# Mamba layer plus FP4 feed-forward on eight cores: the product of the two dt weights moved behind the convolution, the rows of B made earlier, and the FFN's exponents written to PSUM in two rounds

## The chip, the cores and the metric

The kernel runs on the 8 cores of one Trainium2 chip. Every core works on two of the sixteen sequences (512 tokens) and holds all weights; the cores don't talk to each other. The metric is the device time of the slowest core, in microseconds (us). A time is the median of several executions. Times of single instructions come from one profiled execution, in which every core was recorded.

## The reference

Per token of 128 channels `x`: a layer norm, then the sum of `x`, a Mamba block and a feed-forward network (FFN) with 4-bit quantisation, both on the normalised input.

```python
xz = einsum('bld,ed->ble', x, in_proj_w);  x_in, z = split(xz)
x_in = silu(causal_conv4(x_in, conv_w) + conv_b)            # 256 channels
dbc = einsum('bld,ed->ble', x_in, x_proj_w)                 # 256 | 16 | 16
delta_in, Bp, Cp = dbc[..., :256], dbc[..., 256:272], dbc[..., 272:]
delta = softplus(einsum(delta_in, dt_proj_w) + dt_proj_b)
h = exp(delta * A) * h + delta * B * x_in                   # 16 states, 256 steps
y = sum_s(h * C) + D * x_in;  out = (y * silu(z)) @ out_proj_w.T
# FFN, H=128, I=352: q() rounds blocks of 16 to the FP4 grid
gate, up = q(x) @ q(w_gate).T, q(x) @ q(w_up).T
ffn = q(silu(gate) * up) @ q(w_down).T
```

## The kernel before

One program is written out for five engines, each with its own fixed order of instructions, joined by semaphores. TensorE (PE) multiplies and transposes, VectorE (DVE) scans, ScalarE (ACT) takes exponentials and moves results out of PSUM, GpSimd (POOL) multiplies in SBUF, SyncE (SP) issues most DMAs. What an engine does next is only its own list; a wait that is not met holds all that stands behind it on that engine.

**The front.** DVE normalises `x` when it has landed. PE transposes the weights `dtw_nat` and `in_nat` and the normalised input `xn`; ACT copies what PE transposed into SBUF (`dtwT`, `inT`, `xnT`). The 256 inner channels are two halves. For half 1 PE makes the projection in `misc_ps[1]` and DVE runs the four convolution taps over it (`conv_x`, lines 506 and 511). For half 0 the taps are folded into the weights: ACT scales (line 365), PE transposes (line 767, `turned_taps`), ACT copies `convT` (line 373), and four products (line 773) make the convolved input in `misc_ps[0]`. The two projections that lead to delta are folded into one weight, `deltaT`, by four products `delta_weights(kb, c)` (line 789), three of them ahead of the half-1 projection and the last behind the turn of the taps. ACT then makes `x_in` (lines 387 and 390), PE the rows of B and C (line 823), ACT copies them to `bc_copies` (line 394, `moved["bc"]`), and from there SP stores them to DRAM and spreads them over 128 partitions as `b_rows` by broadcast DMAs. PE makes delta in two halves out of `deltaT`, ACT the softplus (`dt`, lines 396 and 398), then four small products (line 834) put B of the first four states into PSUM banks.

**The loop.** There are 8 groups `n` (two halves, four groups of states each) with 4 scans `j` each, so scan number m = 4n + j runs from 0 to 31, all on DVE (line 564, one after the other). A scan needs `dA`, an exponential by ACT (line 339, `expo(n, j)`), and `dbx` = dt\*x\*B, made by DVE for group 0 and by POOL for the others (line 697). After a group PE turns the states (line 733), ACT copies them (`hT`, line 346), PE sums them over C (line 756). For `n` = 1 to 3 two products `keep_warm` (line 762), whose result nobody reads, stand in PE's list.

**The FFN between the scans.** In group 0 PE makes gate and up, ACT the silu (lines 412 and 415), DVE the product (line 571). PE turns the down weights in group 1 (`turn_down`, line 848), ACT copies them in group 2 (`move_down`, line 404), ahead of `expo(3, 0)`. The hidden layer is quantised on 128x1408 values: POOL divides by the scale (`by_rcp`, line 230; it waits for `turned_down`, as it writes where the down weights lay), DVE takes the exponent behind scan 13 (line 231, `exponent`), `step_up` behind scan 15 (line 234), `step_off` behind scan 17 (line 235), POOL multiplies back (`by_scale`, line 237).

## Time and profile before

| what | us |
|---|---|
| median of 3 runs | 89.82 (89.74 to 89.87) |
| the profiled execution, its own time | 89.64 |
| span of its slowest core (core 3), first to last instruction | 87.9 |
| spans of the eight cores | 84.1 to 87.9 |
| busy on core 3: DVE / PE / ACT / POOL | 72.9 / 72.1 / 58.0 / 57.2 |

Every core has the same list of instructions; they differ in when DMAs land and in the clock that TensorE is granted. What lies outside the slowest span is 89.64 - 87.86 = 1.78 us. A row of the timeline has start and duration, then engine, line, operation, what is written and read, the shape and how many records were merged; a PE row counts two records to an fp32 matmul. In brackets stands idle time and what ended it.

### The profile page before, as it was taken

The numbers are of one execution on the slowest core, as the hardware profiler recorded it, in microseconds if no ns is written. First come the engines' busy times: TensorE is split into PE (matmuls) and PEld (weight loads), VectorE is DVE, ScalarE is ACT, GpSimd is POOL, SyncE is SP. The second block draws the span as 40 slices with busy tenths as digits, with TensorE's granted clock in tenths as the row PEclk, the third lists the DMA queues.
The fourth block names the chain that finished last, engine by engine and source line by source line (L and its number), as shares of the span: only waits on it lengthen the run. The fifth ranks groups of instructions, "written<-read, shape, count | busy, mean of one in ns | idle before, by whom it ended". The sixth has DMA issues, their size and how long they took to land.

```text
span 87.9 us, 1533 instructions; the slowest of 8 cores (84.1 to 87.9 us)
## 1 busy us (share of the span) xinstructions
PE 72.1 (82%) x585; PEld 49.1 (56%) x585; DVE 72.9 (83%) x101; ACT 58.0 (66%) x103; POOL 57.2 (65%) x35
## 2 busy tenths in 40 slices
PE   3945899999998999871999990499499997998970
PEld 2304575533424456661885840486089996996860
DVE  0006994999969999999999889999998949999950
ACT  5002761989369999987689960668399999874000
POOL 6700008231991299499399999999999999945000
PEclk9999999999999999998589999999999999999999
DMA  0989960000158759954996000075000000000004
GB/s 7 176 255 244 340 265 0 0 0 0 30 54 162 267 121 233 240 133 160 380 403 246 24 0 0 0 257 220 0 7 0 0 0 0 7 0 0 0 0 119
DMA packets 6258, 9.56 MB, mean 109 GB/s; under 512 B 1510, under 2 KB 4556, under 8 KB 6124
## 3 DMA queue, kind: packets, MB, share of 16 engines
q1 hardware_dynamic: 5980, 9.22, 34.4%
q10 hardware_dynamic: 272, 0.26, 1.3%
q8 instruction: 4, 0.07, 0.3%
q14 instruction: 2, 0.02, 0.1%
HBM read 8.07 MB, written 1.41 MB: 108 GB/s over the span
## 4 chain that ended last, share of the span: by engine, by line
DMA 30%; DVE 20%; PE 14%; ACT 12%; issue 12%; SPq 6%; POOL 3%; POOLq 0%
DMA b_rows<-bc_rows_dram 15%; DVE hs L564 11%; DMA x_sb<-in_L_attn_x 7%; DMA c_diag_dram<-bc_copies 7%; PE misc_ps L773 5%; ACT dA_ps L339 4%; ACT hT L346 3%; PE dA_ps L789 3%; POOL fp_quotients L230 3%; DVE dbx L580 2%; SPq L291 2%; SPq L302 2%; DMA bc_rows_dram<-bc_copies 2%; PE misc_ps L883 2%; DVE fp_quotients L234 2%
## 5 line engine op out<-in xcount | busy, mean ns | idle before, releaser
L697 POOL TENSOR_TENSOR dbx<-u,b_rows 128x1024 f32<-128x1024 f32 x14 | 36.3, 2619 | 6.3 <-DMA b_rows<-bc_rows_dram 4.9
L564 DVE TENSOR_TENSOR_SCAN hs<-dA_ps,dbx 128x512 f32<-128x512 f32 x30 | 34.8, 1204 | 1.4 <-ACT dA_ps L339 1.4
L339 ACT ACTIVATE dA_ps<-dt,A_col 128x510 f32<-128x510 f32 x30 | 20.7, 700 | 7.7 <-DVE hs L564 7.5
L733 PE MATMUL turn_ps<-ident,hs 128*128 128x128 f32 x112 | 16.9, 296 | 8.1 <-DVE hs L564 7.7
L733 PEld LDWEIGHTS turn_ps<-ident,hs 128*128 128x128 f32 x112 | 14.4, 197 | 12.1 <-DVE hs L564 10.4
L346 ACT COPY hT<-turn_ps 128x512 f32<-128x512 f32 x28 | 15.3, 599 | 1.9 <-PE turn_ps L733 1.5
L230 POOL TENSOR_TENSOR fp_quotients<-fp_values,ffn_scale 128x1120 f32<-128x1120 f32 x1 | 2.1, 2096 | 9.8 <-DVE ffn_scale L228 9.8
L756 PE MATMUL y_ps<-hT,c_diag 128*32 128x128 f32 x224 | 8.0, 291 | 0.0
L756 PEld LDWEIGHTS y_ps<-hT,c_diag 128*32 128x32 f32 x224 | 6.5, 145 | 1.1 <-issue 0.5
L466 DVE BATCH_NORM_STATS2 stats<-x_sb 128x6 f32<-128x128 f32 x4 | 0.9, 280 | 6.9 <-DMA x_sb<-in_L_attn_x 6.9
L762 PE MATMUL misc_ps<-ident 128*128 128x512 f32 x12 | 5.7, 601 | 0.0
L237 POOL TENSOR_TENSOR fp_quotients<-fp_quotients,ffn_scale 128x384 f32<-128x384 f32 (+1 forms) x3 | 3.3, 1096 | 3.3 <-DVE fp_quotients L235 3.3
L779 PE MATMUL misc_ps<-ident 128*128 128x512 f32 x4 | 3.8, 1101 | 1.5 <-POOL ident L663 1.5
L231 DVE TENSOR_SCALAR fp_steps<-fp_quotients 128x1120 int32<-128x1120 int32 (+1 forms) x2 | 4.2, 2076 | 0.8 <-POOL fp_quotients L230 0.8
L351 ACT ACTIVATE rstd<-meanvar 128x4 f32<-128x4 f32 x1 | 0.2, 205 | 6.2 <-DVE meanvar L469 6.2
L235 DVE SCALAR_TENSOR_TENSOR fp_quotients<-fp_steps,fp_quotients 128x384 f32<-128x384 f32 (+2 forms) x3 | 3.7, 1230 | 0.0
L773 PE MATMUL misc_ps<-xnT,convT 128*128 128x512 f32 x8 | 3.6, 592 | 0.0
L773 PE MATMUL misc_ps<-xnT,inT 128*128 128x512 f32 x6 | 3.2, 642 | 0.3 <-DVE dbx L553 0.3
L789 PE MATMUL dA_ps<-dtwT,xp_nat 128*128 128x256 f32 x8 | 3.4, 571 | 0.0
L580 DVE TENSOR_TENSOR dbx<-hs,b_rows 128x512 f32<-128x512 f32 x4 | 3.3, 867 | 0.0
L878 PE MATMUL misc_ps<-downT,hqT 128*128 128x128 f32 (+1 forms) x24 | 3.0, 274 | 0.0
L767 PE MATMUL turn_ps<-ident,dtw_nat 128*128 128x128 f32 x4 | 1.1, 435 | 2.3 <-DMA xp_nat<-in_L_attn_x_proj_w 2.3
(142 smaller groups left out, 130.5 us busy)
## 6 DMA issues: line engine op xcount, KB each, us to landing
b_rows<-bc_rows_dram SPq DMA_DIRECT2D x10, 512.0 KB, 8.8
c_diag_dram<-c_diag SPq DMA_DIRECT2D x1, 1024.0 KB, 4.8
c_diag<-c_diag_dram SPq DMA_DIRECT2D x1, 768.0 KB, 12.4
x_sb<-in_L_attn_x SPq DMA_DIRECT2D x1, 256.0 KB, 6.2
dtw_nat<-in_L_attn_dt_proj_w ACTq DMA_DIRECT2D x1, 256.0 KB, 5.2
xp_nat<-in_L_attn_x_proj_w SPq DMA_DIRECT2D x1, 256.0 KB, 6.3
in_nat<-in_L_attn_in_proj_w SPq DMA_DIRECT2D x1, 256.0 KB, 5.3
c_diag<-c_diag_dram SPq DMA_DIRECT2D x1, 256.0 KB, 6.8
```

The lines of the kernel that those rows point to most:

```text
L230: by_rcp = lambda eng, sc, src, q: eng.tensor_tensor(blk(q), blk(src), wide(sc, 2), ALU.mult)
L231: exponent = lambda eng, q, stp: eng.tensor_scalar(stp.bitcast(I32), q.bitcast(I32), EXP_BITS, STEP_BITS, ALU.bitwise_and, ALU.bitwise_or)
L339: act.activation(cols(dA_bank(m)[:, :]), cols(dt[:, half, :]), ACT.Exp, scale=A_col[:, half, s:s + 1]).then_inc(exp_done, 1)
L346: act.copy(hT[:, n % 2, 4 * q:4 * q + 4, :].rearrange("p o d -> p (o d)"), turn_ps[q % 2][:, :]).then_inc(hT_moved, 1)
L564: dve.tensor_tensor_scan(out=hs[n % 3][:, TOK * j:TOK * j + TOK], data0=dA_bank(m)[:, :], data1=dbx[n % 3][:, j, :], initial=0.0, op0=ALU. ...
L580: dve.tensor_tensor(prod[:, j, :], hs[(STEPS - 1) % 3][:, TOK * j:TOK * j + TOK], c_rows[:, j, :], ALU.mult).then_inc(multiplied, 1)
L697: pool.tensor_tensor(dbx[n % 3][:, 2 * p:2 * p + 2, :], u[:, half, :].unsqueeze(1).broadcast_to([P, 2, TOK]), b_rows[:, SG * sg + 2 * p:SG ...
L733: last = pe.transpose(turn_ps[q % 2][:, o * P:o * P + P], cols[:, 4 * q + o, :], ident[:, :])
L756: last = pe.matmul(y, lhsT=by_off(c_diag[:, sg, :])[:, off, :], rhs=hT[:, n % 2, off, :], start=False, stop=(n in (NSG - 1, STEPS - 2) and ...
L762: pe.matmul(bank_in[:, :], lhsT=ident[:, :], rhs=ident[:, :].unsqueeze(1).broadcast_to([P, TILES, P]), start=True, stop=True)
L773: last = pe.matmul(ps, lhsT=l, rhs=r, start=(k == 0), stop=(k == len(lhs) - 1))
L789: return pe.matmul(dA_ps[0][:, DI * kb:DI * kb + DI], lhsT=xp_nat[:, c, kb * P:kb * P + P], rhs=dtwT[:, c, :], start=(c == 0), stop=(c == 1))
```

## The change

1. **Waits for weights.** `delta_in` and `conv_in` are split into `dtw_in`, `xp_in`, `in_in` and `conv_in`, so that each first use waits for its own DMA.
2. **Fold of the dt weights.** Of the four `delta_weights` one stays ahead of the half-1 projection, one goes behind the products of the convolution, two behind those of the rows of B and C. ACT's copy of `deltaT` and the two `D_diag` go behind the copy `bc_copies`.
3. **Rows of B.** The banks of the four rows are now `y_ps[0], misc_ps[1], y_ps[1], misc_ps[0]`; rows 0 and 1 are made ahead of the delta products, 2 and 3 behind them. The projections of z are taken in the order 1, 0.
4. **Output weights.** `woT` gets a tile of its own. Its two turns leave the front and stand behind `turn_down`; its copy stands in ACT's list behind `move_down`.
5. **Warm products** write `y_ps[1]` and now stand ahead of `turn_down` and of `start_y(1)`.
6. **Exponents.** The two `misc_ps` banks become one tensor. The exponent of the hidden values goes to 704 columns of it (`hid_step`), for one half of the tokens at a time: exponent, `step_up`, `step_off`, twice, each behind one of the scans 13 to 18. POOL's `by_scale` waits for all six.

```diff
-        misc_ps = [bank(f"misc_ps{q}") for q in range(2)]
+        misc_pair = ctx.enter_context(nc.psum_tensor("misc_ps", [P, 1024], F32))
+        misc_ps = [misc_pair[:, 512 * q:512 * q + 512] for q in range(2)]
+        hid_step = misc_pair[:, 0:TILES // 2 * HID]
...
-            return (*y_ps, *misc_ps)[s]
+            return (y_ps[0], misc_ps[1], y_ps[1], misc_ps[0])[s]
...
                 last.then_inc(moved_down, 1)
+                act.wait_ge(turned_wo, 1)
+                act.copy(woT[:, :, :].rearrange("p c n -> p (c n)"), misc_ps[1][:, 0:DI]).then_inc(moved_wo, 1)
...
+            first_round = SG * 3 + 1
+            def round_hid(i):
+                half, what = i // 3, i % 3
+                cols = slice(half * TILES // 2 * HID, (half + 1) * TILES // 2 * HID)
+                if i == 0:
+                    dve.wait_ge(qh_p, 1)
+                dve.wait_ge(qh_v, 5 + i)
+                (exponent, step_up, step_off)[what](dve, H_[2][:, cols], hid_step[:, :]).then_inc(qh_v, 1)
...
-                    pool.wait_ge(qh_v, 8)
+                    pool.wait_ge(qh_v, 11)
...
             pe.wait_ge(moved_dtw, 1)
-            for kb, c in ((0, 0), (0, 1), (1, 0)):
-                delta_weights(kb, c)
+            pe.wait_ge(xp_in, 16)
+            delta_weights(0, 0)
...
+                if 1 <= n <= 3:
+                    if n == 2:
+                        pe.wait_ge(moved_down, 1)
+                    keep_warm(y_ps[1])
                 if n == 1:
                     turn_down()
                 if n == 3:
                     start_y(1)
-                if 1 <= n <= 3:
-                    if n == 2:
-                        pe.wait_ge(moved_down, 1)
-                    keep_warm(misc_ps[1])
```

PE's list in the front, from the fold of the dt weights (`dtwT,xp_nat`) to the rows of B (`bc_copies,ident`). Before:

```order
L789 MATMUL dA_ps<-dtwT,xp_nat 128x256 x3
L773 MATMUL misc_ps<-xnT,inT 128x512
L767 MATMUL y_ps<-ident,tap_nat 128x128 x4
L789 MATMUL dA_ps<-dtwT,xp_nat 128x256
...
L814 MATMUL dA_ps<-ident,wo_nat 128x128 x2
L773 MATMUL misc_ps<-xnT,convT 128x512 x4
L823 MATMUL y_ps<-x_in,bcT 128x512 x2
L773 MATMUL y_ps<-x_in,deltaT 128x512 x2
L773 MATMUL misc_ps<-x_in,deltaT 128x512 x2
L834 MATMUL y_ps<-bc_copies,ident 128x512 x2
L834 MATMUL misc_ps<-bc_copies,ident 128x512 x2
```

and after the change:

```order
L803 MATMUL dA_ps<-dtwT,xp_nat 128x256
L787 MATMUL misc_ps<-xnT,inT 128x512
L781 MATMUL y_ps<-ident,tap_nat 128x128 x4
...
L787 MATMUL misc_ps<-xnT,convT 128x512 x4
L803 MATMUL dA_ps<-dtwT,xp_nat 128x256
L834 MATMUL y_ps<-x_in,bcT 128x512 x2
L803 MATMUL dA_ps<-dtwT,xp_nat 128x256 x2
L842 MATMUL y_ps<-bc_copies,ident 128x512
L842 MATMUL misc_ps<-bc_copies,ident 128x512
L787 MATMUL y_ps<-x_in,deltaT 128x512 x2
L787 MATMUL misc_ps<-x_in,deltaT 128x512 x2
```

Two of the fold's products now stand between the rows of B and C and the delta products, and one between the convolution and the rows.

PE's list at the end of group 1 (`hs` are states to be turned, `fp_quotients` the down weights, `ident` alone the warm products). Before:

```order
L733 MATMUL turn_ps<-ident,hs 128x128 x8
L848 MATMUL y_ps<-ident,fp_quotients 128x128 x2
L848 MATMUL y_ps<-ident,fp_quotients 96x128
L762 MATMUL misc_ps<-ident 128x512 x2
L733 MATMUL turn_ps<-ident,hs 128x128 x8
```

and after the change:

```order
L747 MATMUL turn_ps<-ident,hs 128x128 x8
L776 MATMUL y_ps<-ident 128x512 x2
L870 MATMUL y_ps<-ident,fp_quotients 128x128 x2
L870 MATMUL y_ps<-ident,fp_quotients 96x128
L781 MATMUL misc_ps<-ident,wo_nat 128x128 x2
L747 MATMUL turn_ps<-ident,hs 128x128 x8
```

The warm products have moved ahead of the down weights, and the turns of the output weights stand behind them.

DVE's list in groups 3 and 4, from scan 10 on. Before:

```order
L564 SCALAR_TENSOR_TENSOR hs<-dA_ps,dbx 128x512 x4
L231 TENSOR_SCALAR fp_steps<-fp_quotients 128x1408
L564 SCALAR_TENSOR_TENSOR hs<-dA_ps,dbx 128x512 x2
L234 SCALAR_TENSOR_TENSOR fp_quotients<-fp_steps,fp_quotients 128x1408
L564 SCALAR_TENSOR_TENSOR hs<-dA_ps,dbx 128x512 x2
L235 SCALAR_TENSOR_TENSOR fp_quotients<-fp_steps,fp_quotients 128x1408
```

and after the change:

```order
L574 SCALAR_TENSOR_TENSOR hs<-dA_ps,dbx 128x512 x4
L237 TENSOR_SCALAR misc_ps<-fp_quotients 128x704
L574 SCALAR_TENSOR_TENSOR hs<-dA_ps,dbx 128x512
L240 SCALAR_TENSOR_TENSOR fp_quotients<-misc_ps,fp_quotients 128x704
L574 SCALAR_TENSOR_TENSOR hs<-dA_ps,dbx 128x512
L241 SCALAR_TENSOR_TENSOR fp_quotients<-misc_ps,fp_quotients 128x704
L574 SCALAR_TENSOR_TENSOR hs<-dA_ps,dbx 128x512
L237 TENSOR_SCALAR misc_ps<-fp_quotients 128x704
L574 SCALAR_TENSOR_TENSOR hs<-dA_ps,dbx 128x512
L240 SCALAR_TENSOR_TENSOR fp_quotients<-misc_ps,fp_quotients 128x704
L574 SCALAR_TENSOR_TENSOR hs<-dA_ps,dbx 128x512
L241 SCALAR_TENSOR_TENSOR fp_quotients<-misc_ps,fp_quotients 128x704
```

Three operations on 1408 columns have become six on 704, with a scan between any two.

## Rows read from the trace of the kernel before

**Rows 1.** Span and mean granted TensorE clock of three of the eight cores.
```profile
core 1: 87.1 us, clock 0.937
...
core 3: 87.9 us, clock 0.981
...
core 5: 87.2 us, clock 0.941
```

**Rows 2.** Timeline, PE of core 1, the front: start, duration, engine, line.
```profile
11.59 2.77 PE L789 MATMUL dA_ps<-dtwT,xp_nat 128*128 128x256 f32 x6
14.15 1.32 PE L773 MATMUL misc_ps<-xnT,inT 128*128 128x512 f32 x2
...
16.82 3.60 PE L773 MATMUL misc_ps<-xnT,convT 128*128 128x512 f32 x8
...
25.70 1.13 PE L834 MATMUL y_ps<-bc_copies,ident 32*128 32x512 f32 x4
```

**Rows 3.** Timeline, ACT of core 1, from the front to group 0.
```profile
17.84 0.37 ACT L377 COPY bcT<-dA_ps 128x256 f32<-128x256 f32 x1
...
25.80 0.69 ACT L398 ACTIVATE dt<-misc_ps,small_T 128x512 f32<-128x512 f32 x1 [1.03 <-PE misc_ps L773]
...
31.99 1.09 ACT L412 ACTIVATE silu_z<-misc_ps 128x512 f32<-128x512 f32 x2
```

**Rows 4.** Timeline, DVE of core 1, group 0 and group 1.
```profile
36.93 2.33 DVE L564 TENSOR_TENSOR_SCAN hs<-dA_ps,dbx 128x512 f32<-128x512 f32 x2
39.18 0.87 DVE L597 TENSOR_REDUCE misc_ps<-fp_values 128x44 f32<-128x704 f32 x1
39.96 2.33 DVE L564 TENSOR_TENSOR_SCAN hs<-dA_ps,dbx 128x512 f32<-128x512 f32 x2
```

**Rows 5.** Timeline, PE of core 1, group 1.
```profile
46.83 0.49 PE L848 MATMUL y_ps<-ident,fp_quotients 128*128 128x128 f32 x3
47.16 1.88 PE L762 MATMUL misc_ps<-ident 128*128 128x512 f32 x4
48.87 1.08 PE L733 MATMUL turn_ps<-ident,hs 128*128 128x128 f32 x8
```

**Rows 6.** Timeline, ACT of core 1, between groups 2 and 3.
```profile
47.54 0.61 ACT L404 COPY downT<-y_ps 128x128 f32<-128x128 f32 x3
48.01 1.45 ACT L339 ACTIVATE dA_ps<-dt,A_col 128x510 f32<-128x510 f32 x2
```

**Rows 7.** Timeline, DVE of core 1, groups 2 to 4 (scans 10 to 13 first).
```profile
46.40 4.69 DVE L564 TENSOR_TENSOR_SCAN hs<-dA_ps,dbx 128x512 f32<-128x512 f32 x4
51.01 2.17 DVE L231 TENSOR_SCALAR fp_steps<-fp_quotients 128x1408 int32<-128x1408 int32 x1
53.10 2.33 DVE L564 TENSOR_TENSOR_SCAN hs<-dA_ps,dbx 128x512 f32<-128x512 f32 x2
55.34 1.60 DVE L234 SCALAR_TENSOR_TENSOR fp_quotients<-fp_steps,fp_quotients 128x1408 f32<-128x1408 f32 x1
```

**Rows 8.** Timeline, PE of core 7, group 1: the down weights.
```profile
43.38 0.49 PE L848 MATMUL y_ps<-ident,fp_quotients 128*128 128x128 f32 x3
```

**Rows 9.** Timeline, DVE of core 7 (scans 10 to 13, then the exponent).
```profile
44.29 4.55 DVE L564 TENSOR_TENSOR_SCAN hs<-dA_ps,dbx 128x512 f32<-128x512 f32 x4
48.77 1.40 DVE L231 TENSOR_SCALAR fp_steps<-fp_quotients 128x1408 int32<-128x1408 int32 x1
```

**Rows 10.** Timeline of core 3: DVE behind scan 13.
```profile
50.87 3.02 DVE L231 TENSOR_SCALAR fp_steps<-fp_quotients 128x1408 int32<-128x1408 int32 x1 [0.76 <-POOL fp_quotients L230]
```

**Rows 11.** Timeline, POOL of core 3, groups 4 and 5.
```profile
50.80 12.84 POOL L697 TENSOR_TENSOR dbx<-u,b_rows 128x1024 f32<-128x1024 f32 x4
```

**Rows 12.** Busy time by stretch; the column after POOL is the granted clock. Core 1.
```profile
8.00:14.70 6.70, 6.16 (x18) 4.39 (x19) 5.69 (x21) 3.59 (x11) 0.31 (x1) 0.50 0.70 242
...
42.10:45.40 3.30, 3.06 (x32) 2.64 (x36) 3.27 (x5) 2.33 (x4) 3.30 (x2) 0.50 0.94 387
```

**Rows 13.** The same for core 7.
```profile
41.00:44.00 3.00, 3.00 (x48) 2.61 (x47) 3.00 (x4) 2.23 (x4) 2.73 (x2) 1.00 0.75 307
```

More of the change, by code:

```diff
@@ L378, in _ @@
                      .broadcast_to([P, HALVES, SG, 2 * STATES])).then_inc(moved_bcT, 1)
-            act.copy(small_T[:, :], dA_ps[1][:, 0:4 * STATES + 3 * HALVES + DI]).then_inc(moved_small, 1)
-            act.wait_ge(turned_delta, 1)
-            act.copy(deltaT[:, :, :].rearrange("p c e -> p (c e)"), dA_ps[0][:, :]).then_inc(moved_deltaT, 1)
+            act.copy(small_T[:, :], dA_ps[1][:, 0:4 * STATES + 3 * HALVES]).then_inc(moved_small, 1)
             act.wait_ge(moved_small, 1)
-            for d in range(HALVES):
-                last = act.activation(D_diag[:, d, :], ident[:, :], ACT.Copy, scale=D_col[:, d:d + 1])
-            last.then_inc(D_ready, 1)
             act.wait_ge(conv_step, TAPS)
@@ L394, in _ @@
             act.copy(bc_copies[:, :], y_ps[0][:, :]).then_inc(moved["bc"], 1)
+            act.wait_ge(turned_delta, 1)
+            act.copy(deltaT[:, :, :].rearrange("p c e -> p (c e)"), dA_ps[0][:, :]).then_inc(moved_deltaT, 1)
+            for d in range(HALVES):
+                last = act.activation(D_diag[:, d, :], ident[:, :], ACT.Copy, scale=D_col[:, d:d + 1])
+            last.then_inc(D_ready, 1)
             act.wait_ge(made["delta"], 1)
@@ L829, in _ @@
                         [x_in[:, k, :] for k in range(HALVES)]).then_inc(made["delta"], 1)
-            for s in range(SG):
-                pe.wait_ge(*((moved["bc"], 1), (dt_done, 1), (dt_done, 2), (conv_step, TAPS))[s])
-                rows = slice(2 * STATES * s, 2 * STATES * (s + 1))
-                pe.matmul(b_bank(s)[:, :], lhsT=ident[rows, 2 * STATES * s + s:2 * STATES * s + s + 1].broadcast_to([2 * STATES, P]),
-                          rhs=bc_copies[rows, :], start=True, stop=True).then_inc(b_made, 1)
+            pe.wait_ge(dt_done, 1)
+            b_over(2)
+            pe.wait_ge(dt_done, 2)
+            b_over(3)
             def turn_gate_up(m):
@@ L849, in turn_down @@
                 last.then_inc(turned_down, 1)
+                pe.wait_ge(hid_done, TILES)
+                turn(misc_ps[1], [wo_nat[:, d * P:d * P + P] for d in range(HALVES)]).then_inc(turned_wo, 1)
             turn_gate_up(0)
@@ L853, in _ @@
             turn(turn_ps[0], [qx[:, t * P:t * P + P] for t in range(TILES)]).then_inc(made["xqT"], 1)
[L854 to L855 removed]
+            for half in (1, 0):
+                pe.wait_ge(dbx_first, (4, 2)[half])
                 product(misc_ps[half][:, :], [inT[:, (1 + half) * P:(2 + half) * P]], [plain]).then_inc(made["z"], 1)
```

67 lines of the change are left out of this document (36 added, 31 removed).

## Prediction, made blind

> **What bounds the kernel now.** I read the spans first, then DVE's timeline, then the lists that feed it. No core waits for another, so the time is the slowest core's: 87.9 us for core 3, 87.2 and 87.1 for cores 5 and 1 [rows 1]; the fastest is 84.1. The profiled execution took 89.64 us, 1.78 more than core 3's 87.86, and the median of the runs is 89.82, so 0.18 above the profile. I work the sum out on core 1, which has no odd wait, and then carry it to cores 5, 3 and 7.
>
> From scan 0 on DVE is busy nearly without a gap, so whatever makes it later moves the end one for one. The reader is to see three places where it has no reserve. First, the start of group 1: scan 4 begins at 36.93 [rows 4], right behind the products with up. That chain comes from ACT: dt of half 1 starts at 25.80 after 1.03 us of waiting for PE [rows 3], and from there ACT is busy without a pause (table loads, exponentials) to the silu of z at 31.99 [rows 3], which frees the bank for the gate products, then up, then DVE. Second, scan 12: ACT's list has the copies of the down weights ahead of its exponential. On core 1 PE ends the down weights at 47.32, ACT copies at 47.54 and starts the exponential at 48.01 [rows 5, 6], which lasts some 0.7 (two in 1.45), so scan 12 can start at about 48.76; DVE has nothing else to do then. Third, the FFN's three operations behind scans 13, 15 and 17: 51.01 to 53.10 for the exponent, and 1.60 for `step_up` [rows 7]; `step_off` is of the same length.
>
> **Front: what the convolution gains.** A pass of 128x512 takes 0.43 us at TensorE's upper level: eight in 3.60, of which the last 0.59 is its own length [rows 2]. Six passes of the fold, 128x256, took (2.77-0.63)/5 = 0.43 each, twice what columns cost in the other row, because the clock there was at its lower level, 1.2 GHz: the stretch from 8.00 to 14.70 has a granted clock of 0.50 [rows 12]. Two passes stay, four leave: 1.7 us. But the half-1 projection, now at 12.44 instead of 14.15, still runs at the lower level and takes 2 x 0.86 = 1.7 where its two passes ended their issue 1.16 behind 14.15 [rows 2]. It ends 1.1 us sooner, and the turns of the taps, ACT's copy and the convolution products follow: 15.7 instead of 16.82. The two turns of the output weights and one fold product no longer stand ahead of them. Gain 1.1 us.
>
> **Front: what dt pays.** Behind the convolution PE had the rows of B and C and then eight delta passes. Now it has two fold passes (0.43: at 2.4 GHz a 128x256 pass costs half of 0.43), the rows (4 x 0.43 = 1.72), four fold passes (0.86), two banks of B (1.13 for a pair with its tail, so 0.9 [rows 2]; ACT's copy of `deltaT` runs beside them and ends with them), and the eight delta passes (3.44) with a last tail of 0.16: 7.5 us. Before it was 25.8, where dt starts, less 20.3, where the last convolution pass makes room (16.82 + 3.60 less its overlap of 0.16): 5.5 [rows 2, 3]. dt of half 1 pays 2.0 and has gained 1.1: 0.9 later on core 1, perhaps 0.7 where the clock rises a little sooner. I take **0.8 later**. The rows of B and C leave about 1.1 us sooner, which DVE's first four products feel (their banks 0 and 1 are ready beforehand), so scan 0 comes at about the same time (0.2 sooner to 0.3 later). But ACT's chain from dt is without a pause, so silu, gate, up and with them scan 4 come 0.8 later. Edits with no cost of their own: the split waits for weights (on the late cores the layer norm, not a weight, releases the turns), the other bank order, the smaller copy `small_T`, and D's diagonals, which run while PE makes delta.
>
> **Group 1 to 3: the warm products.** They move ahead of the down weights. Four passes cost 48.87 - 47.16 = 1.71 us [rows 5]. Behind PE's turns stand three readers: ACT's copies, POOL's `by_rcp`, PE's next group. ACT cannot pass them: it now waits 1.71 longer, then copies the down weights, then `woT` as well, 128x256, for which a copy of that shape took 0.37 [rows 3], 0.27 when the next follows at once; I take 0.3. The exponential of scan 12 is thus **2.0 later**, and scan 12 with it. That holds where scan 12 had no reserve, as on core 1, with the clock at 0.50 from 42.10 to 45.40 while PE turns group 1 [rows 12]. On core 7 the clock was 1.00 there [rows 13]; the down weights ended at 43.87 and scan 12 started at 46.54 (44.29 and two scans of 1.13) [rows 8, 9], 2.67 later instead of 1.44. There 1.2 of the 2.0 are hidden, and 0.8 remain. `by_rcp` ends 2.8 behind the down weights and the exponent comes 4.0 behind them (1.44 + 0.3 and two scans), so it does not wait; DVE loses nothing more.
>
> **Exponents.** Six operations on 704 columns, each touching PSUM. The nearest row is the reduction of 704 columns from SBUF into PSUM: 39.18 to the next scan at 39.96, so 0.78 [rows 4]. Bounds: half of `step_up`, 0.75, below; 0.9 above. I take 0.79, six are 4.7. Before: on core 1 2.09 + 1.52 + 1.52 = 5.1 [rows 7], so **0.4 less**. On core 7 the exponent took 1.31 between scans [rows 9], so 4.35 before and 0.4 more now. On core 3 it came 0.76 late behind POOL and took 3.02 [rows 10]: 6.8 before, 2.1 less now. The long exponents end when a POOL operation ends: on core 3 POOL started its product at 50.80, and four of them took 12.84, 3.2 each against 2.35 elsewhere [rows 10, 11]. So DVE and POOL shut each other out. The Trainium skill, SBUF — State Buffer, section "Who interferes with whom", has this as an exclusive lock on a shared pair of ports, which a DVE operation with at most one SBUF input outside the two-port modes does not take; by it the six new ones never wait. Against the change speaks VectorE: DVE Perf Modes, section "Why PSUM operands drop a tier": fp32 with a PSUM operand runs at one element a cycle, so the exponent loses its double rate. As an estimate, the first takes some 1.3 off the 5.1 of core 1 and the second puts 0.8 back. POOL gets its 3.4 us back but waits for the last of the six, which comes one scan later; it still reaches `by_scale` ahead of need.
>
> **The sum.** Core 1: 87.1 + 0.8 + 2.0 - 0.4 = 89.5. Core 5 has the same waits: 87.2 + 2.4 = 89.6. Core 3: 87.9 + 0.8 + 2.0 - 2.1 = 88.6. Core 7: 84.1 + 0.8 + 0.8 + 0.4 = 86.1. The slowest is then 89.6, plus 1.78 outside: **91.4 us**, against 89.64 of the profile and 89.82 of the median. The forecast's own range is 90.5 to 92.4.
>
> **Rivals.**
> (a) *The late core gets it back.* If the slowest core of the timed runs is one of core 3's kind (rows of B late, DVE waiting for POOL), the earlier rows and the missing lock repay the stall there: 88.6 + 1.78 = 90.4. For it: core 3 was the slowest. Against: the others then pass it.
> (b) *Faster: TensorE at its upper level over the front.* At 2.4 GHz the half-1 projection and the turns of the taps take half, the convolution gains some 2.6 instead of 1.1, and dt comes 0.6 sooner instead of 0.8 later; with the upper level in group 1 too the stall is 0.8. 87.2 - 0.6 + 0.8 - 0.4 = 87.0, with 1.78 88.8. It decides when the front gains over 2.4 us. Against it: the change makes no more work for PE there, and cores 1 and 5 had 0.50 for nearly seven microseconds [rows 12].
> (c) *PSUM exponents wait for POOL after all.* Each of the two would wait for a product of 2.35 as the old one did, 1.0 to 1.5 more each: 93.5.
> (d) *Nothing measurable.* The stall at scan 12 is half as long and (a) holds: 89.6 to 90.0.
>
> **Chances.** Forecast 0.66, (a) 0.13, (b) 0.10, (c) 0.05, (d) 0.06. A measurement of this kernel can tell about 0.2% from no change. Faster by more than that: (b) and a little of (d), 0.12; within 0.2%: 0.04; slower: 0.84. The range for 8 times in 10 reaches from (d)'s low end, 89.7, to the forecast's upper bounds (dt 1.3 later, six operations of 0.9), 92.6; it leaves out (b), (c).
>
> **What would show it.** Right: DVE's scan 12 begins behind an idle stretch of 1.5 to 2.5 us that ACT ends; ACT's wait ahead of the down copies grows by 1.7; dt of half 1 starts later, while `bc_copies` is sooner; six DVE operations of about 0.87 each, none waiting; POOL's products all near 2.35. Wrong: no idle time at scan 12 (the down weights reached ACT in time), a dt that is not later, a granted clock of 1.00 through the front of the slow cores, or exponents above 1.2 us.

## The result, and the profile after

| what | before | after |
|---|---|---|
| median, us | 89.78 (6 runs, 89.09 to 92.51) | 93.10 (6 runs, 91.59 to 94.42) |
| ratio of the times, 95% interval | | 1.0318 (1.0218 to 1.0419) |
| the profiled execution, us | 89.64 | 92.81 |
| span of its slowest core | 87.86 (core 3) | 91.03 (core 5) |

The changed kernel is 3.2% slower. The direction was forecast, the size was not: 91.4 was the forecast, and 93.1 lies 0.5 above the top of the range, 92.6. Some executions are slow ones, which all ratios and intervals leave out (after the change three of six; the other three have a mean of 92.44, just inside the range), while medians and means of spans take them all. What lies outside the slowest span is 92.81 - 91.03 = 1.78, as before, so everything is in the spans. The answer to [rows 1], spans and mean granted TensorE clock after the change:

```profile
core 1: 88.0 us, clock 0.961
...
core 5: 91.0 us, clock 0.904
core 6: 87.8 us, clock 0.961
```

**The front of core 1**, timeline of PE, against [rows 2]. The turn of in_nat (the weights of the projection) starts at 9.48 before and at 9.49 after, so the two can be laid side by side:

```profile
11.04 1.06 PE L803 MATMUL dA_ps<-dtwT,xp_nat 128*128 128x256 f32 x2
12.02 2.07 PE L787 MATMUL misc_ps<-xnT,inT 128*128 128x512 f32 x2
...
15.62 3.70 PE L787 MATMUL misc_ps<-xnT,convT 128*128 128x512 f32 x8 [0.29 <-ACT convT L380]
19.16 0.59 PE L803 MATMUL dA_ps<-dtwT,xp_nat 128*128 128x256 f32 x2
19.59 1.88 PE L834 MATMUL y_ps<-x_in,bcT 128*128 128x512 f32 x4
21.31 1.03 PE L803 MATMUL dA_ps<-dtwT,xp_nat 128*128 128x256 f32 x4
22.27 0.69 PE L842 MATMUL y_ps<-bc_copies,ident 32*128 32x512 f32 x1
...
23.32 1.98 PE L787 MATMUL y_ps<-x_in,deltaT 128*128 128x512 f32 x4
```

The convolution starts at 15.62 instead of 16.82, 1.2 sooner (1.1 forecast). The size is partly luck: the turn of `xn` came 0.36 sooner, and the turns of the taps took 0.99 (13.89 to 14.88) where they had taken 0.43, since the lower clock now reached into them; the prediction had neither. Behind the convolution come two fold passes, the rows of B and C, four fold passes, two banks of B, and only at 23.32 the delta products. ACT's side, against [rows 3]:

```profile
21.51 0.59 ACT L396 COPY bc_copies<-y_ps 128x512 f32<-128x512 f32 x1 [0.16 <-PE y_ps L834]
22.37 0.59 ACT L398 COPY deltaT<-dA_ps 128x512 f32<-128x512 f32 x1 [0.28 <-PE dA_ps L803]
...
27.06 0.69 ACT L405 ACTIVATE dt<-misc_ps,small_T 128x512 f32<-128x512 f32 x1 [1.03 <-PE misc_ps L787]
...
33.25 1.09 ACT L421 ACTIVATE silu_z<-misc_ps 128x512 f32<-128x512 f32 x2
```

dt of half 1 starts at 27.06 against 25.80, and the silu of z at 33.25 against 31.99: both 1.26 later, and scan 4 too (38.19 against 36.93). So ACT's chain behind dt passes a delay on whole. The rows of B and C leave 0.95 sooner (21.51 against 22.46).

**The front of the slowest core.** Core 5, PE's timeline, and below it the windows of the same core (the column after POOL is the granted clock):

```profile
9.19 0.90 PE L781 MATMUL y_ps<-ident,in_nat 128*128 128x128 f32 x3 [3.36 <-DMA in_nat<-in_L_attn_in_proj_w]
...
15.33 5.51 PE L787 MATMUL misc_ps<-xnT,convT 128*128 128x512 f32 x8 [0.26 <-ACT convT L380]
```

```profile
8.00:15.00 7.00, 5.81 (x18) 3.67 (x18) 4.65 (x9) 2.79 (x9) 1.45 (x1) 0.55 0.62 218
15.00:19.00 4.00, 3.74 (x7) 1.61 (x6) 4.00 (x8) 2.77 (x5) 1.70 (x2) 0.50 0.00 0
```

Here PE had been idle for 3.36 us ahead of in_nat's turn, and the clock stood at 1.2 GHz until 19.0. The eight convolution passes took 5.51 us instead of 3.70; they had begun 0.3 sooner than on core 1, so x_in, dt and scan 4 came 1.5 later than there. Against core 5 of the kernel before, scan 4 is 2.8 later (39.70 for 36.90). In the profile before, the eight passes took 3.60 on all eight cores.

**Groups 1 to 3**, core 2, against [rows 5 to 7]. PE, ACT and DVE:

```profile
48.32 1.93 PE L776 MATMUL y_ps<-ident 128*128 128x512 f32 x4
50.09 0.49 PE L870 MATMUL y_ps<-ident,fp_quotients 128*128 128x128 f32 x3
50.42 0.38 PE L781 MATMUL misc_ps<-ident,wo_nat 128*128 128x128 f32 x2
```

```profile
50.62 0.59 ACT L411 COPY downT<-y_ps 128x128 f32<-128x128 f32 x3 [1.47 <-PE y_ps L870]
51.09 0.39 ACT L414 COPY woT<-misc_ps 128x256 f32<-128x256 f32 x1
51.36 1.33 ACT L345 ACTIVATE dA_ps<-dt,A_col 128x510 f32<-128x510 f32 x2
```

```profile
52.10 2.34 DVE L574 TENSOR_TENSOR_SCAN hs<-dA_ps,dbx 128x512 f32<-128x512 f32 x2 [2.03 <-ACT dA_ps L345]
54.36 0.87 DVE L237 TENSOR_SCALAR misc_ps<-fp_quotients 128x704 int32<-128x704 int32 x1
55.14 1.21 DVE L574 TENSOR_TENSOR_SCAN hs<-dA_ps,dbx 128x512 f32<-128x512 f32 x1
56.26 0.87 DVE L240 SCALAR_TENSOR_TENSOR fp_quotients<-misc_ps,fp_quotients 128x704 f32<-128x704 f32 x1
```

The warm products stand first; ACT waits 1.47 for the down weights, copies two weights, and scan 12 finds DVE idle for 2.03. Six cores show 1.89 to 2.03 of this, the same six that had a lower clock in group 1; cores 1 and 6 show 0.48; before, core 2 had 0.24 there. The six new operations push the next scan by 0.78 each (54.36 to 55.14) and none has an idle stretch ahead of it.

The page's costliest groups, of the slowest core, say the same from GpSimd's side: 2377 ns a product against 2619 before, so the stretched ones of [rows 11] are gone.

```profile
L574 DVE TENSOR_TENSOR_SCAN hs<-dA_ps,dbx 128x512 f32<-128x512 f32 x30 | 35.2, 1207 | 3.7 <-ACT dA_ps L345 3.7
L711 POOL TENSOR_TENSOR dbx<-u,b_rows 128x1024 f32<-128x1024 f32 x14 | 32.9, 2377 | 6.9 <-DMA b_rows<-bc_rows_dram 6.9
```

One gain was not foreseen. DVE of core 1 near the end, the product with C behind scan 29, first before and then after the change:

```profile
76.26 2.04 DVE L580 TENSOR_TENSOR dbx<-hs,b_rows 128x512 f32<-128x512 f32 x2
```

```profile
77.58 1.27 DVE L590 TENSOR_TENSOR dbx<-hs,b_rows 128x512 f32<-128x512 f32 x2
```

Before, GpSimd's product of silu(z) with the rows of C ended at 77.16, after this product of DVE had begun; now at 77.53, as it begins. Scans 28 to 31 take 6.06 instead of 6.5 us.

### The profile page after: what moved, and what is told of

Read it like the earlier page. It is cut to its first block, busy times and chain, and to the rows that moved or that the text cites. A ratio compares the mean times of both kernels' runs of the same rounds, so it can differ in the third digit from the quotient of the medians.

```text
span 91.0 us, 1543 instructions; the slowest of 8 cores (87.8 to 91.0 us)
## 1 busy us (share of the span) xinstructions
PE 76.2 (84%) x585; PEld 51.4 (57%) x585; DVE 71.6 (79%) x104; ACT 58.2 (64%) x104; POOL 53.4 (59%) x35
## 4 chain that ended last, share of the span: by engine, by line
PE 52%; ACT 18%; DVE 13%; DMA 8%; issue 5%; SPq 1%
PE misc_ps L787 13%; PE turn_ps L747 10%; DVE hs L574 10%; DMA in_nat<-in_L_attn_in_proj_w 8%; PE y_ps L770 6%; ACT dA_ps L345 5%; PE y_ps L776 4%; ACT hT L352 3%; PE dA_ps L803 2%; PE misc_ps L907 2%; PE y_ps L787 2%; PE y_ps L781 2%; PE y_ps L834 2%; PE misc_ps L902 1%; ACT L418 1%
## 5 line engine op out<-in xcount | busy, mean ns | idle before, releaser
L711 POOL TENSOR_TENSOR dbx<-u,b_rows 128x1024 f32<-128x1024 f32 x14 | 32.9, 2377 | 6.9 <-DMA b_rows<-bc_rows_dram 6.9
L770 PE MATMUL y_ps<-hT,c_diag 128*32 128x128 f32 x224 | 9.2, 318 | 0.0
L787 PE MATMUL misc_ps<-xnT,convT 128*128 128x512 f32 x8 | 5.5, 853 | 0.3 <-ACT convT L380 0.3
L776 PE MATMUL y_ps<-ident 128*128 128x512 f32 x12 | 5.6, 593 | 0.0
L793 PE MATMUL misc_ps<-ident 128*128 128x512 f32 x4 | 3.8, 1101 | 1.5 <-POOL ident L677 1.5
L236 POOL TENSOR_TENSOR fp_quotients<-fp_values,qh_scale 128x1408 f32<-128x1408 f32 x1 | 2.6, 2593 | 3.8 <-PE y_ps L870 3.8
L787 PE MATMUL misc_ps<-xnT,inT 128*128 128x512 f32 x6 | 4.0, 775 | 0.0
L243 POOL TENSOR_TENSOR fp_quotients<-fp_quotients,qh_scale 128x1408 f32<-128x1408 f32 x1 | 2.6, 2601 | 2.2 <-DVE fp_quotients L241 2.2
L787 PEld LDWEIGHTS misc_ps<-xnT,convT 128*128 128x128 f32 x8 | 2.1, 281 | 2.9 <-issue 2.5
L781 PE MATMUL y_ps<-ident,in_nat 128*128 128x128 f32 x3 | 0.9, 439 | 3.4 <-DMA in_nat<-in_L_attn_in_proj_w 3.4
```

The lines of the kernel that those rows point to most:

```text
L236: by_rcp = lambda eng, sc, src, q: eng.tensor_tensor(blk(q), blk(src), wide(sc, 2), ALU.mult)
L243: by_scale = lambda eng, sc, q: eng.tensor_tensor(blk(q), blk(q), wide(sc, 1), ALU.mult)
L711: pool.tensor_tensor(dbx[n % 3][:, 2 * p:2 * p + 2, :], u[:, half, :].unsqueeze(1).broadcast_to([P, 2, TOK]), b_rows[:, SG * sg + 2 * p:SG ...
L770: last = pe.matmul(y, lhsT=by_off(c_diag[:, sg, :])[:, off, :], rhs=hT[:, n % 2, off, :], start=False, stop=(n in (NSG - 1, STEPS - 2) and ...
L776: pe.matmul(bank_in[:, :], lhsT=ident[:, :], rhs=ident[:, :].unsqueeze(1).broadcast_to([P, TILES, P]), start=True, stop=True)
L787: last = pe.matmul(ps, lhsT=l, rhs=r, start=(k == 0), stop=(k == len(lhs) - 1))
```

## The experiments

Twelve kernels ran, four at a time on one chip, and the kernel before ran beside each set of four. The ratio is to the kernel before of the same set, with its 95% interval; for "after, again" there is none. Since the slowest of eight cores is an extreme, the mean of all core spans is given too, and how many of the core spans have a mean clock below 0.95.

| kernel | set | ratio | median us (runs) | mean span | median slowest | clock < 0.95 |
|---|---|---|---|---|---|---|
| before | 1 | 1 | 89.26 (25) | 86.07 | 87.50 | 60 of 200 |
| before | 2 | 1 | 89.30 (19) | 85.84 | 87.50 | 33 of 152 |
| before | 3 | 1 | 89.09 (7) | 85.78 | 87.30 | 14 of 56 |
| after, again | 2 | - | 93.05 (4) | 88.74 | 91.25 | 9 of 32 |
| no warm products in group 1 | 1 | 1.0083 (1.0021 to 1.0145) | 91.00 (10) | 87.37 | 89.20 | 18 of 80 |
| warm products behind | 1 | 1.0080 (1.0032 to 1.0128) | 90.47 (10) | 87.12 | 88.70 | 10 of 80 |
| fold product in the gap | 1 | 1.0207 (1.0128 to 1.0285) | 91.23 (5) | 88.16 | 89.40 | 9 of 40 |
| exponents alone | 1 | 0.9917 (0.9867 to 0.9967) | 88.63 (10) | 85.57 | 86.80 | 23 of 80 |
| that, fold early | 2 | 0.9909 (0.9864 to 0.9953) | 88.39 (10) | 85.13 | 86.60 | 0 of 80 |
| change, fold early | 2 | 1.0151 (1.0060 to 1.0242) | 90.45 (5) | 87.18 | 88.70 | 1 of 40 |
| rows behind delta | 2 | 0.9952 (0.9901 to 1.0003) | 88.96 (10) | 86.60 | 87.20 | 10 of 80 |
| fold in two gaps | 3 | 0.9790 (0.9710 to 0.9870) | 87.17 (4) | 84.63 | 85.35 | 0 of 32 |
| warm ahead of in_nat | 3 | 1.0206 (1.0151 to 1.0261) | 90.83 (4) | 88.05 | 89.00 | 0 of 32 |
| fold left out | 3 | 0.9811 (0.9751 to 0.9872) | 87.30 (4) | 84.67 | 85.50 | 3 of 32 |
| fold in three gaps | 3 | 0.9837 (0.9770 to 0.9904) | 87.87 (4) | 84.94 | 86.10 | 0 of 32 |

The two sets of runs of the changed kernel together (10 executions) have a median of 93.06, a mean span of 88.94 and 27 of 80 cores below 0.95; 13 of these are below 0.91, with a mean span of 91.4 against 88.3 for cores at 0.95 or more. Eight of the ten executions have such a core, it is always the slowest, and they took 92.81 to 94.42; the other two took 91.59 and 90.84, on both sides of the forecast of 91.4. Below 0.91 are 18 of 408 core spans of the kernel before. The share below 0.95 is only a rough sign: it is 107 of 408 for the kernel before, as a stretch at the lower clock in group 1 or at the end counts too.

**The changed kernel again.**

> The changed kernel once more, without an edit, beside three other kernels on one chip. Its front is that of the kernels without the stall at scan 12, whose eight core spans had a mean of 87.12 (all runs); with 2.0 of stall on the cores with the lower clock in group 1 it should have 89.1, and its slowest core 90.7 to 91.3. A rival, that the difference of the changed kernel to those came from the chip that it had run on: the mean would be below 88.3.

It held: 93.05 us and a mean span of 88.74 (89.1 expected, below 88.3 by the rival), so the size of the loss doesn't belong to one chip. Its profile shows the slow convolution on two cores (PE, timeline):

```profile
7.51 0.90 PE L781 MATMUL y_ps<-ident,in_nat 128*128 128x128 f32 x3 [1.35 <-DMA in_nat<-in_L_attn_in_proj_w]
...
13.65 5.44 PE L787 MATMUL misc_ps<-xnT,convT 128*128 128x512 f32 x8 [0.26 <-ACT convT L380]
```

```profile
8.76 0.55 PE L781 MATMUL y_ps<-ident,in_nat 128*128 128x128 f32 x3 [1.22 <-DMA in_nat<-in_L_attn_in_proj_w]
...
15.37 5.81 PE L787 MATMUL misc_ps<-xnT,convT 128*128 128x512 f32 x8 [0.26 <-ACT convT L380]
```

The first is core 5, the second core 7, the slowest (91.4 us, the next 89.3). Core 5 has a mean clock of 0.960 all the same, so that figure doesn't find every such core. PE had been idle for only 1.35 and 1.22 ahead of in_nat's turn on these two, while the first profile's cores 0 and 7, with 3.21 and 3.03, took 3.70 for the eight passes: the length of that idle time alone doesn't sort the cores.

### The stall at scan 12

**No warm products in group 1.** `keep_warm` only for `n` = 2 and 3:

```diff
-                if 1 <= n <= 3:
+                if 2 <= n <= 3:
```

> The changed kernel without the two warm products of group 1; the turns of the down weights then follow those of the states directly, as before the change. My theory: on cores whose TensorE has a granted clock of 0.50 while it turns group 1, scan 8 to scan 12 takes 5.8 instead of 7.5 (5.5 before the change), 1.7 less, since only the copy of the output weights is left (0.3); the slowest core ends about 1.7 sooner than in the changed kernel, 1.5 over the kernel before. Rival one, TensorE loses its clock without the warm products and pays with slower transposes in groups 2 and 3: less than 1.0 of it comes back. Rival two, the stall is that of the late front (scan 4 starts 1.3 later) and not of the warm products: scan 8 to 12 stays at 7.5.

**Warm products behind.**

```diff
                 if n == 1:
                     turn_down()
+                    keep_warm(misc_ps[1])
+                    turn_wo()
...
+                if n == 3:
+                    move_wo()
```

> The changed kernel with its group 1 in another order: the turns of the down weights come first, then the warm products, then the turns of the output weights, and ScalarE copies the output weights behind the last exponential of scan 13 instead of ahead of that of scan 12. Everything else of the change stays. My theory: the 2.0 us at scan 12 come back in full (scan 8 to 12 takes 5.5 on every core), and the time is 1.2 over the kernel before, all of it from the front. Rival: the front's delay has only used up a reserve that the stall at scan 12 hides, so that less than 1.5 comes back.

DVE of core 2, scans 10 to 13 in one row, first without the warm products, then with them behind:

```profile
47.57 4.63 DVE L574 TENSOR_TENSOR_SCAN hs<-dA_ps,dbx 128x512 f32<-128x512 f32 x4
```

```profile
47.19 4.56 DVE L578 TENSOR_TENSOR_SCAN hs<-dA_ps,dbx 128x512 f32<-128x512 f32 x4
```

The idle stretch of 2.03 is gone in both. Scan 8 to scan 12 takes 5.4 to 5.9 and 5.4 to 5.7 instead of 7.5. The mean spans are 1.4 and 1.6 below that of the changed kernel (88.74 less 87.37 and 87.12), a little under the 1.7 and 2.0 of the six cores, as two of eight hardly stalled. The two rivals of the first text fall; that of the second, less than 1.5, falls only narrowly. The time of the second, 1.2 over the kernel before, is as expected. The second order keeps the warm products and costs nothing at scan 12: it was the position that cost (of the warm products, and of the copy of `woT`, which moved with them), not the work.

**Exponents alone** (the kernel before with part 6 of the change):

```diff
-                    if n == 3 and j == 1:
-                        dve.wait_ge(qh_p, 1)
-                        exponent(dve, *H_[2:]).then_inc(qh_v, 1)
...
+                    if SG * n + j >= first_round and SG * n + j < first_round + 6:
+                        round_hid(SG * n + j - first_round)
```

> The kernel before with the sixth part of the change alone: exponents to PSUM, six operations of 704 columns behind scans 13 to 18. The warm products of groups 2 and 3 write another bank and that of group 3 stands ahead of the start of y, since their old bank now holds the exponents; those of group 1 stay behind the turns of the down weights. My theory: six operations of 0.78, no wait for GpSimd, GpSimd's products near 2.4, and at the end 0.45 less between scan 28 and the end of scan 31; together 0.4 to 0.9 below the kernel before on the cores whose exponent took 2.1, 2.5 on a core like core 3 of the profile; the time 0.8 to 1.5 below the kernel before. Rival: the gain is taken back behind the last operation, since GpSimd's multiply by the scale comes one scan later, and the time is within 0.2 of the kernel before. Rival two: the end gains nothing, as the 0.45 at the tail belongs to the moved front; then 0.4 less.

88.63 against 89.26, ratio 0.9917 (0.9867 to 0.9967); the mean span is 0.50 lower. This part pays, by less than I gave it. The end is 0.45 shorter here too (scans 28 to 31 in 6.04), with the old front: so that gain is the exponents', and rival two falls. The mean span of "warm products behind" is 1.55 above it: this is what the front costs, the convolutions at the lower clock among it, since those two kernels differ in the front and in `woT` alone.

### The front: the two prices

The distance from the later of its two inputs (the end of the convolution products, the end of the half-1 x_in) to dt of half 1 is the same within 0.1 on all cores of the kernel before, 5.38, and of the changed one, 7.72: 2.34 more. I took one edit back at a time; both kernels have the group 1 of "warm products behind".

**Change, fold early** (rows of B still ahead of delta): all four `delta_weights` directly behind the turn of the dt weights, and ACT's copies of `dtwT` and `deltaT` earlier to match.

```diff
+            pe.wait_ge(moved_dtw, 1)
+            pe.wait_ge(xp_in, 16)
+            for kb, c in ((0, 0), (0, 1), (1, 0), (1, 1)):
+                last = delta_weights(kb, c)
+            last.then_inc(turned_delta, 1)
             pe.wait_ge(in_in, 16)
```

> The changed kernel with group 1 as in the run with the warm products behind the down weights, and with all four products of the dt fold where TensorE waits for in_nat; two rows of B still stand ahead of the delta products. The prediction priced the fold passes behind the convolution at 1.3 and the two rows at 0.9, as terms of a sum: by that the mean of the core spans falls by 1.3, from 87.12 to 85.8. My theory now is that the two lie beside each other: TensorE must wait for ScalarE's copy of the rows of B and C anyway, 0.8 behind their products, and two of the fold passes only fill that wait. Then 0.4 to 0.6 is gained, 86.6, and delta's first product still starts 1.0 to 1.1 behind the end of that copy.

**Rows behind delta** (fold still behind the convolution):

```diff
-            pe.wait_ge(moved["bc"], 1)
-            b_over(0)
-            pe.wait_ge(conv_step, TAPS)
-            b_over(1)
             pe.wait_ge(moved_deltaT, 1)
```

> The changed kernel with group 1 as in the run with the warm products behind the down weights, and rows 0 and 1 of B made behind the delta products, as before the change; the fold stays behind the convolution. By the prediction's prices 0.9 comes back (mean of the core spans 86.2). My theory: delta's first product then waits for the fold's last pass and ScalarE's copy of deltaT, which ScalarE makes behind its copy of the rows of B and C; it starts 0.8 behind the end of that copy's row instead of 1.22, so 0.4 comes back (86.7). A third way: VectorE's first products wait longer for the rows and scan 0 is 0.5 later, without a cost to scan 4.

PE of core 3 with the fold early:

```profile
20.49 2.06 PE L840 MATMUL y_ps<-x_in,bcT 128*128 128x512 f32 x4
23.33 0.69 PE L846 MATMUL y_ps<-bc_copies,ident 32*128 32x512 f32 x1 [0.77 <-ACT bc_copies L398]
...
24.39 1.98 PE L792 MATMUL y_ps<-x_in,deltaT 128*128 128x512 f32 x4
```

and with the rows behind delta:

```profile
18.02 1.88 PE L839 MATMUL y_ps<-x_in,bcT 128*128 128x512 f32 x4
19.73 1.03 PE L808 MATMUL dA_ps<-dtwT,xp_nat 128*128 128x256 f32 x4
21.44 1.98 PE L792 MATMUL y_ps<-x_in,deltaT 128*128 128x512 f32 x4 [0.68 <-ACT deltaT L398]
```

With the fold early the distance is 7.48 (2.10 more than before the change), with the rows behind delta 7.42 (2.04 more); with both edits it was 2.34. So each edit alone costs nearly the whole, since each makes PE wait for a copy by ACT: 0.77 for the rows of B and C, 0.68 for `deltaT`. In the changed kernel the passes of one fill the wait of the other. As terms of a sum (1.3 for the fold, 0.9 for the rows) they were both wrong, though their total was nearly right. On the mean span the rows give 0.52 back (86.60 for 87.12, as expected; 0.3 if each is set against the kernel before of its own set); the fold gives nothing (87.18), and both theories missed there. On four cores its eight passes (3.8 us) end at 12.3 or later and in_nat's turn with the whole front comes late; and core 2 has the slow convolution, though the same stretch was full of work at the upper clock:

```profile
6.24 1.99 PE L805 MATMUL dA_ps<-dtwT,xp_nat 128*128 128x256 f32 x8 [0.68 <-ACT dtwT L357]
...
11.01 1.60 PE L792 MATMUL misc_ps<-xnT,inT 128*128 128x512 f32 x2 [1.66 <-ACT xnT L371]
...
14.14 5.78 PE L792 MATMUL misc_ps<-xnT,convT 128*128 128x512 f32 x8 [0.26 <-ACT convT L382]
```

**Fold left out.** Two of the four products are dropped, which makes deltaT a part of the product; nothing is added:

```diff
-            for kb, c in ((0, 0), (0, 1), (1, 0)):
-                delta_weights(kb, c)
+            delta_weights(0, 0)
```

> The kernel with the exponents alone, with two of the four products of the dt fold left out altogether (so deltaT is only a part of the product); nothing is added anywhere. It prices a sooner convolution by itself. By the prediction dt moves with the convolution: 0.9 to 1.1 sooner, and the mean of the core spans falls from 85.57 to 84.6. My theory: where VectorE's four taps over half 1 are last, behind the scales of the FFN weights, the sooner convolution is worth nothing, and ScalarE's copies of deltaT and the diagonals hold x_in as before; 0.3 to 0.5 is gained (85.2), with the convolution's start 0.9 to 1.2 sooner against the landing of in_nat.

The mean span fell by 0.9 against the exponents alone, and by 0.6 if each is set against the kernel before of its own set. My theory gave 0.3 to 0.5 and falls, or nearly; the prediction's way gave 84.6, and 84.67 was measured. A likely reason, not tested: on cores where DVE's taps are last a sooner convolution lets ACT be done with its copies when they end. 2.34 less 0.6 to 0.9 is 1.4 to 1.7, and the front's price was 1.55.

### The front: the clock

**Fold product in the gap:**

```diff
             turn(y_ps[0], [tap_nat[:, k, :] for k in range(TAPS)]).then_inc(turned_taps, 1)
+            delta_weights(0, 1)
```

> The changed kernel with one of the four products of the dt fold put back between the turns of the taps and the convolution, where TensorE waits 0.3 for ScalarE's copy; behind the convolution there are three instead of four. My theory, that dt pays for each fold pass behind the convolution: dt of half 1 comes 0.4 sooner on cores with the upper clock there, scan 4 the same, and the time is 0.4 below the changed kernel (2.8 over the kernel before). A second theory, that TensorE's clock stays at its lower level through the convolution on the slowest cores because those products left a gap ahead of it: in core 5 the eight convolution passes took 5.5 instead of 3.6 at a granted clock of 0.50; with the product in the gap they take 3.6 on every core, and the slowest core gains 1.5 or more. If only the first holds, one or more cores still show 5 or more for the eight passes.

Mean span 88.16, 0.6 below the changed kernel where 0.4 was expected from the pass alone; but one core of its profile still has 4.51 for the eight passes, and 9 of 40 are below 0.95. For the second theory the result is mixed: the slowest core gained 1.85 (1.5 or more expected), but the eight passes were not short on every core.

**Warm ahead of in_nat.** The changed kernel with two products more, that nobody reads:

```diff
+            for _ in range(2):
+                pe.matmul(misc_ps[0][:, :], lhsT=ident[:, :], rhs=ident[:, :].unsqueeze(1).broadcast_to([P, TILES, P]),
+                          start=True, stop=True)
             pe.wait_ge(in_in, 16)
```

> The changed kernel with two products more, whose result nobody reads, on TensorE between the turn of the dt weights and that of in_nat, where it waits 2.0 to 3.4; nothing else moves. In the changed kernel 21 of 80 core spans (two sets of runs) have a mean clock below 0.95, and those below 0.91 are 2.5 to 3 longer than the rest; in the profile that was the core with eight convolution passes at the lower clock. My theory: the idle stretch ahead of in_nat's turn is what leaves the clock at its lower level so long; with it filled no core has a mean clock below 0.93, the eight passes take 3.7 on all cores, the slowest core is 89.6 instead of 91.3, and the mean of the spans falls by 0.5 or more. Rival: what counts is the short gap right ahead of the convolution (0.3), and the share of slow cores stays. A cost: on cores whose dt weights land at 6.8 the turn of in_nat comes up to 0.4 later.

(The share in that text was miscounted: it is 27 of 80.) Core 1, windows:

```profile
8.00:15.00 7.00, 5.83 (x22) 2.90 (x21) 5.87 (x17) 4.00 (x13) 1.53 (x1) 1.00 0.60 219
15.00:19.00 4.00, 4.00 (x11) 2.01 (x12) 4.00 (x8) 2.73 (x5) 1.62 (x2) 1.00 0.00 0
```

The granted clock is 1.00 in both windows on all eight cores, and the durations agree: the half-1 projection takes 1.13 on every core, where it had taken 1.53 to 2.08; the eight passes take 3.70 everywhere, no span of 32 is below 0.95, none of the 32 is longer than 89.4 us (the 13 of the changed kernel are 90.3 to 92.6), the slowest core falls from 91.25 to 89.0 and the time to 90.83. The stall at scan 12 is untouched (six cores still take 7.4 from scan 8). So these two products ahead of in_nat's turn kept the convolution at the upper clock, and adding work to TensorE made the kernel faster: by 2.2 us in the medians, by 1.0 in the ratios (1.0318 in the first comparison and 1.0206 here, whose intervals overlap). That it is the idle stretch which counts is not shown: with the fold early one core had the slow convolution although work stood in that stretch. And the kernel before idled too. Its core 1:

```profile
8.38 1.11 PE L767 MATMUL turn_ps<-ident,dtw_nat 128*128 128x128 f32 x4 [3.41 <-DMA xp_nat<-in_L_attn_x_proj_w]
9.48 0.90 PE L767 MATMUL y_ps<-ident,in_nat 128*128 128x128 f32 x3
```

It went on from 8.38 without a break, and with four fold passes more, where the changed kernel turned the dt weights at 6.78, idled again to 9.49 and had less to do ahead of the convolution. But six other cores of the kernel before did idle ahead of in_nat's turn, for 1.17 to 2.79, and their eight passes took 3.60; so the fold passes that left may count more than the idle time. What brings the lower clock into the convolution, and why on one or two cores of eight, stays open.

### A version that beats both

**Fold early** (the exponents alone, with the fold as above, `dtwT` copied ahead of the statistics, the diagonals of D behind `bc_copies`):

> The kernel with the exponents alone, and its front in another order: all four products of the dt fold stand directly behind the turn of the dt weights, where TensorE waits 2 to 3.4 for in_nat; each first use waits for its own DMA; ScalarE copies dtwT before it waits for the statistics, deltaT before it waits for the turns of the taps, and makes the diagonals of D behind the copy of the rows of B and C. My theory: the convolution starts 1.1 to 1.5 sooner, nothing is added behind it, and the half-1 part of x_in no longer waits for ScalarE's copies (0.4 to 0.6 sooner where VectorE's four taps are last). dt 0.5 to 1.0 sooner; the mean of the core spans 0.6 below that of the exponents alone (85.57), the time 1.4 below the kernel before. Rival one: VectorE's taps over half 1 are last on most cores, and only 0.3 is gained. Rival two: the products run at the lower clock (0.43 a pass, 3.4 in all) and push in_nat's turn and everything behind it: 0.5 or more slower.

88.39 us; no span below 0.95. The mean fell by 0.44 of the 0.6 expected, but by 0.2 if each is set against the kernel before of its own set, and the ratios, 0.9909 and 0.9917, show no gain over the exponents alone. On the late cores (0 and 3) the convolution starts only at 17.0, behind the eight passes, as in rival two.

**Fold in two gaps:** two products ahead of in_nat's turn, two behind the turns of `xn`, where PE waits for ACT's copy.

```diff
+            delta_weights(0, 0)
+            delta_weights(0, 1)
             pe.wait_ge(in_in, 16)
...
+            delta_weights(1, 0)
+            delta_weights(1, 1).then_inc(turned_delta, 1)
             plain = xnT[:, :, PAD:PAD + SEQ]
```

> The kernel with the fold ahead of in_nat's turn, but only two of its four products stand there; the other two stand behind the turns of the normalised input, where TensorE waits for ScalarE's copy of it (1.05 in that run). That run's late cores (x at 7.0) had eight passes at the lower clock, 8.78 to 12.56, with in_nat's turn behind them. My theory: on these cores in_nat's turn comes 1.7 sooner and the convolution 0.5 to 1.0 sooner; on cores with x at 5 nothing changes. Mean of the core spans 84.8 instead of 85.13, slowest 86.0 instead of 86.6, the time 2.0 below the kernel before. Rival: the lower clock over the first half-1 product takes it back, and the two are the same within 0.2.

**Fold in three gaps:** the last product behind the turns of the taps.

> As the run with the fold in two gaps, with its last product behind the turns of the taps, as in the kernel before, and ScalarE's copy of deltaT behind the x_in of half 1. Against that run the half-1 product is 0.2 to 0.4 sooner, so VectorE's taps on late cores too; the gap ahead of the convolution is filled. Mean of the core spans 84.7, the time 2.1 below the kernel before. Rival: deltaT's copy now stands between the two x_in on ScalarE and delays the second by up to 0.5 on cores whose convolution is early: 85.1.

PE of core 1 with two gaps:

```profile
8.58 2.08 PE L797 MATMUL dA_ps<-dtwT,xp_nat 128*128 128x256 f32 x4 [0.68 <-ACT dtwT L355]
10.44 0.85 PE L778 MATMUL y_ps<-ident,in_nat 128*128 128x128 f32 x3
11.08 1.06 PE L809 MATMUL turn_ps<-ident,xn 128*128 128x128 f32 x4
11.94 1.92 PE L797 MATMUL dA_ps<-dtwT,xp_nat 128*128 128x256 f32 x4
...
16.09 3.70 PE L784 MATMUL misc_ps<-xnT,convT 128*128 128x512 f32 x8
19.63 2.06 PE L836 MATMUL y_ps<-x_in,bcT 128*128 128x512 f32 x4
21.53 1.88 PE L784 MATMUL y_ps<-x_in,deltaT 128*128 128x512 f32 x4
```

Two gaps give 87.17 us, ratio to the kernel before 0.979 (0.971 to 0.987), and beat both kernels; the mean (84.63) and the slowest core (85.35) were a little better than expected (84.8 and 86.0). Three gaps gave 87.87, ratio 0.984 (0.977 to 0.990), with a mean between its forecast (84.7) and its rival (85.1); the two intervals overlap, so neither is shown.

## Why the prediction missed

- **What bounds the kernel, and that a delay at dt or at scan 12 reaches the end whole:** right. dt, silu, scan 4: 1.26 each on core 1.
- **The sum by cores:** measured were 88.0 for core 1 (89.5 forecast), 91.0 for core 5 (89.6), 88.4 for core 3 (88.6) and 89.0 for core 7 (86.1). The lower clock in group 1 lay on other cores this time, so the choice of cores 1 and 7 was of no use. On core 5, which set the time, the waits were as forecast (scan 12 2.0 later, 0.4 back from the exponents), but scan 4 came 2.8 later instead of 0.8.
- **"It ends 1.1 us sooner, and the turns of the taps, ACT's copy and the convolution products follow."** On core 1 right in size (1.2), partly by luck. This is the step that failed and put the time out of the range: it took the upper clock for granted in the convolution, because it was there on every core of the profile before. On core 5 the eight passes ran at 1.2 GHz and took 5.51 instead of 3.70, so that the convolution ended 0.45 later than on core 5 before instead of 1.1 sooner. In 13 of 80 core spans the mean clock was below 0.91, and one such core of eight is enough. With two products more ahead of in_nat's turn the slowest core is at 89.0, below the 89.6 forecast. The changed front idles again behind the turn of the dt weights and has four fold passes fewer; which of the two brings the lower clock is open. The split wait, a part of this, had been called an edit with no cost of its own. The rival on the clock looked only for the better direction.
- **"dt of half 1 pays 2.0":** a term too small, 2.34. The fold passes and banks were priced one by one at what their columns take; the two banks took 1.05 for 0.9, four fold passes 0.96 for 0.86, each block of eight 512-column passes 0.1 more. The prices of the parts do not add: 2.1 and 2.04 alone, 2.34 together. And the sooner convolution is worth 0.6 to 0.9 over all cores, not 1.1. Together the front costs 1.55 on the mean span where 0.8 was taken. With 1.6 for the stall and 0.5 back from the exponents that makes 2.65 of the 2.9 by which the mean span grew (88.74 for 85.84).
- **"The exponential of scan 12 is thus 2.0 later":** right in mechanism and size: DVE idle for 2.03 on core 2, scan 8 to 12 at 7.48 against 5.70 on that core and 5.49 on core 1 before. Where the clock was high 0.5 remained, not 0.8. ACT's copy of `woT` took 0.39 in its row, and 0.27 to the next.
- **Exponents:** right. 0.78 each, 4.68 for six (4.7 forecast), none waited, GpSimd's products near 2.38. By the Trainium skill, SBUF — State Buffer, "Who interferes with whom", a DVE operation with at most one SBUF input outside the two-port modes does not contend with GpSimd; the trace agrees, with six operations of 0.86 to 0.88. What was left out is the product with C at the end, which no longer overlaps a product of GpSimd and gained 0.45, most of the 0.50 that the exponents alone took off the mean span.
- **Rivals:** (c) did not come, (a) and (d) neither. (b) came the other way round: the clock decided, by being lower in the convolution.

## What to carry to other kernels

An edit that lets an engine start something sooner also makes an idle stretch behind it, and one that takes work out leaves less ahead of what follows; on TensorE look at the granted clock and at the durations of what follows, on each core, before calling it free. The mean clock of a core is not enough for that. When eight cores run, an event on one of them sets the time, so look at how often it comes and not at one profile. Two edits that both make an engine wait for a copy by another must be priced together, by the chain through that other engine, not by their own passes. Put work that must be done (here the fold) into waits that stand in the profile, a part in each, rather than behind the product that everyone waits for; and where a reader is waiting, put filler behind what it reads.
